# Vision tower: the row maxima of the first 128 queries by a running maximum on VectorE instead of a masked reduction

## The edit

The early scores lose their mask matmul, and their four matmuls now start their own accumulation. In place of the reduction, VectorE runs one scan over the 512 columns of a group. It goes through the columns backwards, from the last key of each head to the first: each element is the larger of the score and of the smaller of the state and a number from a constant tensor, `reset`, that is large and positive everywhere but on the diagonal, where it is large and negative. The state is thus dropped where key and query are equal, and what stands in the column of the first key is the maximum over the keys up to the query. The scan writes all 512 numbers (`runmax`); the transpose picks one column in 128. `runmax` and the late maxima (`mx`) have one copy instead of two, so a maximum now waits for the transposes of the unit just before. The constant tensor is built once.

```diff
+FAR = 1.7e38
+KEPT = 3 * GH * P
...
-        mx = sb("mx", [P, 2, TT * HU])
+        mx = sb("mx", [P, HU])
...
+        reset = arena[:, ARENA - GH * P:]
+        runmax = arena[:, ARENA - KEPT:ARENA - GH * P].rearrange("p (g c) -> p g c", g=2)
...
+            dve.tensor_scalar(reset.rearrange("p (h k) -> p h k", h=GH),
+                              ident[:, :].rearrange("p (o k) -> p o k", o=1).to_broadcast([P, GH, P]), -2 * FAR, FAR,
+                              ALU.mult, ALU.add)
...
             def row_max(v, kv, g):
 
-                b = kv % 2
                 need(dve, s_p1, v * 4 + (2 * g + 1))
-                need(dve, s_mt, v - 1)
-                m = mx[:, b, :].rearrange("p (t h) -> p t h", t=TT)[:, :, GH * g:GH * (g + 1)]
-                dve.tensor_reduce(m[:, 1, :],
+                need(dve, s_mt, v)
+                dve.tensor_reduce(mx[:, GH * g:GH * (g + 1)],
                                   S1[:, 0:1024].rearrange("p (h q) -> p h q", h=GH), AX, ALU.max).then_inc(s_mx, 1)
                 need(dve, s_p1, v * 4 + (2 * g + 2))
-                dve.tensor_reduce(m[:, 0, :],
-                                  S1[:, 1024:1536].rearrange("p (h q) -> p h q", h=GH), AX, ALU.max).then_inc(s_mx, 1)
+                dve.tensor_tensor_scan(runmax[:, g, ::-1], reset[:, ::-1], S1[:, 1024:1536][:, ::-1], -FAR,
+                                       ALU.min, ALU.max).then_inc(s_mx, 1)
...
-                mm(S1[:, 1024:1536].rearrange("p (h q) -> p h q", h=GH), identb[:, :],
-                   maskb[:, :].rearrange("p (o k) -> p o k", o=1).to_broadcast([P, GH, P]),
-                   start=True, stop=False, skip_group_check=True)
                 for j in range(GH):
                     h = GH * g + j
                     ins = mm(S1[:, 1024 + j * P:1024 + (j + 1) * P], QP[0:KQ, r, h, 0:P], KP[0:KQ, r, h, 0:P],
-                             start=False, stop=True, skip_group_check=True)
+                             start=True, stop=True)
...
-                    for tt in range(TT):
-                        ins = pe.transpose(S1[0:HU, 1024 + tt * P:1024 + (tt + 1) * P],
-                                           mx[:, (k + 1) % 2, tt * HU:(tt + 1) * HU], ident[:, :])
+                    firsts = runmax.rearrange("p g (h q) -> p (g h) q", q=P)[:, :, 0]
+                    for tt, m in ((0, firsts), (1, mx[:, :])):
+                        ins = pe.transpose(S1[0:HU, 1024 + tt * P:1024 + (tt + 1) * P], m, ident[:, :])
```

More of the change, by code:

```diff
@@ L139, in tower @@
         MJ = carve(P // 8)
-        assert cur[0] <= ARENA
+        assert cur[0] <= ARENA - KEPT
+        reset = arena[:, ARENA - GH * P:]
+        runmax = arena[:, ARENA - KEPT:ARENA - GH * P].rearrange("p (g c) -> p g c", g=2)
         Y1S = [OS[:, b, 0, :] for b in range(2)]
@@ L203, in tower @@
         top8 = carve(NX)
-        assert cur[0] <= FARENA
+        assert cur[0] <= FARENA - KEPT
         s_cst = sem("s_cst")
```

## What the kernel has to compute

```python
w = jnp.einsum('bhqd,bhkd->bhqk', q, k) / dk
mask = jnp.tril(jnp.ones((S, S), dtype=x.dtype))
w = jax.nn.softmax(w * mask - (1.0 - mask) * NEG_BIG, axis=-1)
a = jnp.einsum('bhqk,bhkd->bhqd', w, v)
```

## Baseline

| | before |
|---|---|
| median of 3 runs | 523.7 us (523.53 to 525.15) |
| the profiled execution | 520.8 us |
| its span | 519.0 us |
| TensorE busy (PE) | 495.5 us, 95% |
| VectorE busy (DVE) | 382.3 us, 74% |
| ScalarE busy (ACT) | 333.6 us, 64% |
| GpSimd busy (POOL) | 317.7 us, 61% |
| share of TensorE in the chain that ended last | 82% |
| share of VectorE in that chain | 5% |

### Profiler output for the unedited kernel

How to read it: one execution, slowest core, us unless ns; L and a number is a source line. 1 busy time by engine, 2 the same in 40 slices (tenths; PEclk the granted TensorE clock), 3 DMA queues, 4 the chain that set the end, 5 groups by cost and what they waited for, 6 DMA issues and landing times.

```text
span 519.0 us, 13338 instructions
## 1 busy us (share of the span) xinstructions
PE 495.5 (95%) x4537; PEld 417.2 (80%) x4537; DVE 382.3 (74%) x703; ACT 333.6 (64%) x519; POOL 317.7 (61%) x456
## 2 busy tenths in 40 slices
PE   8998999999999999999999989998989999999997
PEld 6887878777877877787787767786669999999997
DVE  5688646767876886787688767786957878778765
ACT  2171343676767866776775686676686868778782
POOL 4001252768676876867777667684566677676761
PEclk9999999999999999999999999999989999999999
DMA  7700064586757668676777846867225444445421
GB/s 235 241 2 0 0 110 77 101 126 122 111 109 131 112 113 125 106 118 114 128 129 133 129 92 106 129 136 160 89 74 192 146 161 152 161 155 183 149 91 44
DMA packets 75375, 62.17 MB, mean 120 GB/s; under 512 B 7312, under 2 KB 70848, under 8 KB 75328
## 3 DMA queue, kind: packets, MB, share of 16 engines
q1 hardware_dynamic: 74480, 61.37, 54.7%
q10 hardware_dynamic: 848, 0.19, 0.2%
HBM read 23.52 MB, written 4.19 MB: 53 GB/s over the span
## 4 chain that ended last, share of the span: by engine, by line
PE 82%; ACT 6%; DVE 5%; issue 4%; POOL 2%; DVEq 1%; ACTq 0%; POOLq 0%
PE PO L1478 9%; PE PM L1561 5%; PE PM L1342 5%; PE S L1342 5%; PE S L1452 5%; PE S L1417 4%; PE S L1343 4%; PE S L1344 4%; PE PM L1344 4%; PE PM L1343 4%; PE S L1413 3%; PE PO L1342 3%; PE PO L1377 3%; PE PO L1343 3%; PE PO L1344 3%
## 5 line engine op out<-in xcount | busy, mean ns | idle before, releaser
L499 POOL TENSOR_SCALAR_AFFINE_SELECT PT<-PT 128x512 f32<-128x512 f32 x126 | 77.1, 636 | 56.6 <-ACT PT L809 56.6
L809 ACT ACTIVATE PT<-S 128x1536 f32<-128x1536 f32 x64 | 92.7, 1448 | 6.0 <-PE S L1456 5.3
L1150 DVE TENSOR_REDUCE mx<-S 128x4 f32<-128x1024 f32 x64 | 76.7, 1199 | 24.6 <-PE S L1417 24.5
L1478 PE MATMUL PO<-PT,Va 128*32 128x256 f32 (+1 forms) x1024 | 55.5, 335 | 3.9 <-POOL PT L499 3.9
L457 POOL TENSOR_TENSOR QR<-QF,QB 128x512 f32<-128x512 f32 x32 | 37.0, 1157 | 30.5 <-ACT QB L766 30.0
L1126 DVE RECIPROCAL SC<-SC 128x256 f32<-128x256 f32 x32 | 55.5, 1736 | 0.1
L1478 PEld LDWEIGHTS PO<-PT,Va 128*32 128x32 f32 x1024 | 27.2, 110 | 25.9 <-issue 8.2
L1153 DVE TENSOR_REDUCE mx<-S 128x4 f32<-128x512 f32 x64 | 43.4, 678 | 4.5 <-PE S L1433 4.5
L787 ACT COPY OS<-PO 128x512 f32<-128x512 f32 x32 | 18.7, 585 | 39.0 <-PE PO L1478 39.0
L858 ACT ACTIVATE S<-S,farena 128x256 f32<-128x256 f32 x64 | 26.0, 445 | 25.9 <-PE S L1344 25.8
L1452 PE MATMUL S<-QK 98*128 98x256 bf16 x256 | 38.7, 273 | 3.1 <-ACT PT L809 3.1
(11 more groups left out here) (218 smaller groups left out, 1505.0 us busy)
## 6 DMA issues: line engine op xcount, KB each, us to landing
QK<-QB SPq DMA_DIRECT2D x192, 128.0 KB, 3.9
farena<-in_wx SPq DMA_DIRECT2D x16, 515.0 KB, 3.9
farena<-in_wx SPq DMA_DIRECT2D x16, 512.0 KB, 3.7
hN<-in_x SPq DMA_DIRECT2D x8, 512.0 KB, 9.4
AU<-OS SPq DMA_DIRECT2D x32, 128.0 KB, 3.9
SC<-OS SPq DMA_DIRECT2D x32, 128.0 KB, 3.6
out_h<-fin SPq DMA_DIRECT2D x15, 256.0 KB, 2.1
QK<-mB SPq DMA_DIRECT2D x64, 4.0 KB
```

What stands on the lines that cost most here:

```text
L499: pool.affine_select(out=v, in_=v, compare_op=ALU.is_ge, fill=0.0, base=0, pattern=[[0, GH], [1, P]], channel_multiplier=-1).then_inc(s_se ...
L809: nc.scalar.activation(PT[:, g, :], S2[:, :], ACT.Exp, scale=float(D) ** -0.5).then_inc(s_exp, 1)
L1150: dve.tensor_reduce(m[:, 1, :], S1[:, 0:1024].rearrange("p (h q) -> p h q", h=GH), AX, ALU.max).then_inc(s_mx, 1)
L1478: ins = mm(dst, vb[:, kt, h, :, :].rearrange("p d c -> p (d c)"), pr, start=(kt == 0), stop=(kt == 1), skip_group_check=True)
```

## A guess before measuring

TensorE was taken to bound the kernel (95% busy), with VectorE close behind in attention. A net gain of 0.1 us per image over 16 images, 1.6 us of 523.7, gave 522 us, between 513 and 529.

## Measured

The kernel needs nearly the same time, 0.41% more.

The changed kernel takes 525.2 us (median of 20 runs) where the kernel before takes 523.5 us (20 runs): a ratio of 1.0041, with a 95% interval from 1.0021 to 1.0061. It is slower by 0.4%, although TensorE has 64 matmuls less to do. The profiled execution took 525.84 us, with a span of 524.1 us and a mean granted clock of 0.990 (before: 519.0 us and 0.996).

A forecast was written before the change was run, and what follows sets the result against it.

The forecast's parts named there:

- The scan's length: Each scan replacing a 677 ns reduction on VectorE: two steps per column, 1.19 us, 0.51 us more each, 33 us in all.
- The even unit: Two scans before the transposes add 1.02 us on VectorE, so the transposes come 0.2 us later although two masks are gone.
- The odd unit: VectorE has slack, so TensorE keeps 0.3 of its 0.44 us of masks, as the longer scan delays its first step.
- The net of an image: Even and odd unit of attention together: a gain of 0.1 us per image, 1.6 us over 16 images.
- The rival named in the prediction: Scans of 1.5 us each: even unit loses 0.6 us more per image, about 532 us; slower by over 0.3% had 0.34.

## Looking back

### Why the prediction was wrong

The prediction was 522 us, and the kernel took 525.2: a small gain was forecast, and a small loss came. Its mechanism was right: **the scan takes from VectorE's chain what the masks gave TensorE, and the two cancel almost to nothing.** With the masks out and the reduction kept (which leaves the causal mask out of the early maxima) the kernel is 1.3% faster (515.5 against 521.85 us); with the scan in and the masks kept it is 1.5% slower (528.9 us); together they end at 0.4% slower. That what the scan costs is VectorE's time in series, and not a disturbance of TensorE, was shown with the reciprocal cut to half its columns: it gave the changed kernel back 0.56 us per image with the scan still at 1207 ns, and the kernel before nothing (ratio 0.9999). What failed are two sizes in the sum, and that it took 16 images of one pattern for the whole kernel. An image has two units of attention, an even and an odd one; their times below are means of four each, from one set of transposes of the maxima to the next.

- *The scan's length* was estimated at 1.19 us, two steps per column, and measured at 1.20 us: (1203 - 160) / 512 is 2.04 ns per column, against 1.01 for the reduction. The Trainium skill (DVE: opcode table, instruction layouts, handler registers and perf-mode slots; Datapath and trigger behaviour) says that the scan runs at half throughput; the trace agrees.
- *The even unit* was to lose 0.2 us, because its transposes would have to wait for the last scan; it lost 0.25 (8.70 to 8.95 us). As the prediction put it, VectorE has no pause there, and the transposes now begin 0.08 us behind the last scan, where 0.97 us lay between. But the wait that TensorE shows is another, which the prediction did not name: the second group's early scores wait for the first scan and begin 5.74 us into the unit, where the mask that stood there began after 5.29. TensorE then reaches the transposes as the last scan ends, so both paths give the same size, and that it came out so near is partly luck.
- *The odd unit* was counted at 0.3 us of gain, 0.44 us of masks less a delay of its first step by the longer scan, and this is the term of the sum that failed most: it brought 0.21 us (9.57 to 9.36). With the reduction kept it brought 0.38. The delay was named, and sized too small. The first early scores need the columns of the transposed maxima, and VectorE reads those only behind the last scan and the reciprocal. So these scores begin 2.46 us behind the transposes, where they begin after 2.32 us with the reduction kept: 0.14 of the 0.17 us. With the short reciprocal they begin after 2.30 us, and the odd unit is back at 9.21 us.
- *The net of an image* is therefore a loss of 0.04 us, not a gain of 0.1: 16 images give +0.6 us instead of -1.6. That is 2.2 us of the 3.3 us between forecast and measurement.
- *The step that was left out* is all that lies outside the steady units. Two profiles at the same mean clock of 0.996, 519.0 us before and 520.9 us after, show the 1.9 us between them: 0.8 us have come by the transposes at 120.5 us before and 121.4 us after, only 0.2 us more in the next 15 units, then 0.4 us in the three units from 258 us on, and 0.5 us to the end. In the first units the pipeline is not filled and VectorE's work stands bare ahead of TensorE. From the first transposes to the second it takes 6.31 us before, 6.30 with the masks out and the reduction kept, 6.92 with the masks kept and the scan in, and 6.93 in the changed kernel: the scan alone costs 0.6 us there, and the masks give nothing back until the next unit (8.62 to 8.31). TensorE's timeline ahead of the second transposes, first of the kernel before, then of the changed kernel in its first profile:

```profile
94.47 0.38 PE L1512 MATMUL S<-ident,mx 128*8 128x128 f32 x2 [0.37 <-DVE mx L1153]
```

```profile
93.92 0.40 PE L1435 MATMUL S<-QK 96*128 96x128 bf16 x4 [0.30 <-DVE arena L1158]
...
96.16 0.28 PE L1515 MATMUL S<-ident,arena 128*8 128x128 f32 x1 [0.73 <-DVE arena L1158]
```

For the early scores TensorE did not wait before. The 0.9 us from 258 us on stay open: the router's steps run beside attention there, no run isolates them, and one unit of that stretch, 9.42 us in the profile of the kernel before, took 10.34 us in that of the same kernel with the short reciprocal, though the units ahead of it agree.

- *The rival named in the prediction*, a longer scan, did not happen. The clock, which the prediction did not weigh, takes part in the spread of the single executions (mean clocks from 0.984 to 0.997 and 522.5 to 530.2 us among those of the changed kernel), but does not part the two kernels: run again beside each other they had mean clocks of 0.9942 and 0.9945, and the difference stayed. Matmuls put into one wait behind which the clock had fallen did not change the median (525.35 against 525.5 us).

### What to carry to other kernels

Taking work off the busiest engine is worth only what the engine next to it lets through: here 0.88 us of matmuls per image brought 0.55 us even with VectorE's work unchanged, since in the even units TensorE already waited for VectorE's late maximum (0.20 us before, 0.42 then), and with VectorE relieved by a shorter reciprocal it waited for GpSimd instead (0.39 us). When a change moves work to an engine with 26% of idle time, look for the unit in which that engine has no pause, and price the new instruction there, at every wait on it and not only at the last, and in what that engine does next: here the delay ran on into the unit behind. Price the first units, where nothing hides it, by themselves (0.6 us here). The running maximum took 2.04 ns per column, twice the reduction: it can pay where the engine has slack in that place, or where another VectorE instruction on the path can be shortened with it, as the shorter reciprocal shows.

### What the runs showed of the hardware

A scan of minimum and maximum over 512 float32 columns, one input from PSUM, both inputs and the output read and written backwards, takes 1.20 us, against 0.68 us for a maximum over the same columns. The reciprocal takes 1.73 us for 256 columns and 0.93 us for 128, (1.73 - 0.93) / 128 or 6.3 ns per column. The granted clock is not settled by the program: behind the same wait of 1.70 us it fell to half, 1.2 of 2.4 GHz, in one execution of the changed kernel and stayed at full in another.
